# Attention and expert stages of one transformer layer: another order at the beginning, in the pairs' turn and between the stages

## Chip, cores and metric

The kernel runs on one NeuronCore of a Trainium2 chip. Its five engines work side by side: TensorE (PE, with its weight loads PEld), VectorE (DVE), ScalarE (ACT), GpSimd (POOL) and SyncE (SP), which issues most DMAs. The metric is the device time of one execution in microseconds, as a median of runs.

## What is computed

64 batches of 128 tokens of width 128 pass through cross attention (16 heads of depth 8, 120 keys) and then through a shared feed-forward network and 2 of 8 experts for each token, all in f32. Cut to what matters:

```python
x = x + xattn(layernorm(x), ctx, ctx, Wq, bq, Wk, bk, Wv, bv, Wo, bo)   # softmax(q k / sqrt(8)) v, then Wo
h = layernorm(x)
def swiglu(h, gate_up, down):                    # inner width 938
    g, u = split(h @ gate_up.T, 2)
    return (silu(g) * u) @ down.T
out = swiglu(h, shared_gate_up, shared_down)
probs = softmax(h @ gate_weight.T)
top_p, sel = top_k(probs, 2)
cw = one_hot_sum(top_p / (sum(top_p) + 1e-8), sel)
for e in range(8):
    out = out + cw[:, e] * swiglu(h, experts_gate_up[e], experts_down[e])
return x + out
```

## The kernel before

Every engine has a program of its own, written out by hand, and semaphores order them. An engine does its instructions strictly in the written order, so where a step stands in that order sets what is queued behind it.

The first stage treats the batches in 32 pairs. `pairs_of` runs `body` for pairs 0 and 1, a loop over pairs 2 to 29, and pairs 30 and 31. In the turn of pair n an engine does the attention of pair n, the inputs, queries, keys and first scores of pair n + 1, and the shared network of pair n - 1, whose 8 steps (`gate_up`, `silu_of`, `hidden_of`, `down`) are placed between the attention's steps. A `gate_up` step is six products of 256 columns, as each operand is split into a high and a low part; `up_high_of` (ScalarE) and `up_low_of` (VectorE) do that split for the weights, in four pieces. For the softmax the row maxima of the scores are needed: VectorE reduces them (`maximum`), GpSimd splits them into `spread` (`max_split`, L358 and L360), TensorE transposes that (`max_transposed`, L953), ScalarE copies it to `maxT`, and TensorE subtracts it within `scores_transposed`. The bank that takes the transposes for the first batch of a pair also takes the transposes of the second norm (`x2T`, L999).

ScalarE uses Exp in the attention and SiLU in the network. A one-element activation, `table_cue`, makes it load the other function table ahead of need; in `body` the one for SiLU stands behind `oT_out`, the copy of the attention's output.

`rank`, `router_pick` and `router_rows` find for each token its two experts and a row in each expert's region; GpSimd's `rows_out` scatters the tokens' normed rows there by four indirect DMAs a pair. At the end of the stage 8 DMAs put blank rows behind each region.

The second stage goes over 71 tiles of 256 rows, each of one expert. Which expert and which rows a tile has is in two tables, `expert_i` and `row_i`, which VectorE works out in 12 small dependent steps (L853 to L865) after the last rank; SP reads them with `value_load` for each tile's loads (`load_rows`, `load_up`, `load_down`). TensorE transposes a tile's rows (`rowsT`, L1162), then does its 8 steps; meanwhile ScalarE and VectorE split the next tile's weights. GpSimd adds the results to the output by indirect DMAs.

At the beginning SP issues x of pair 0, `shape_consts` (identity, masks, numbers and the blank rows), the keys' input, the small weights, the bias row, pair 1's inputs, and then the weights of the shared network and of expert 0. PE, ACT, DVE and POOL wait for all three constant loads. VectorE then does the bias sum `bo_all` (after a product on TensorE), the first norms of pairs 0 and 1, the queries, the maxima of pair 0 and the low split of the shared weights. Expert 0's weights are split in the turn of pair 0, the last four pieces of `body` there that no other pair has.

Of the kernel before, what the change touches and what calls it, by code (L numbers as in the profile page):

```python
# [3 lines left out]
F32 = mybir.dt.float32  # L4
# [8 lines left out]
P = 128  # L13
# [30 lines left out]
N_CONSTS = 3  # L44
ZEROS_AT = 6

SHAPE_CONSTS = [P, IN_GROUP, P, EXPERTS, EXPERTS, TILES_B, BLANKS * ROW, 2]
# [3 lines left out]
def build(nc, t):  # L51
# [3 lines left out]
    with ExitStack() as ctx:  # L55
# [11 lines left out]
        def columns(packed, widths):  # L67
# [4 lines left out]
        routed = nc.dram_tensor("routed_rows", [EXPERTS * REGION + SPARE * WIDE, ROW], F32, kind="Internal").ap()  # L72
# [3 lines left out]
        ident, head_mask, before32, iota8, first_row, tile_nos, zero_rows, token_bits = columns(shape_consts, SHAPE_CONSTS)  # L76
        tile_no, token_of = tile_nos[0:1, :], token_bits.bitcast(I32)
        before = sb("before", [P, P], BF16)
# [73 lines left out]
        past = sb("past", [1, TILES_B, EXPERTS])  # L152
        expert_f, skip_f = sb("expert_f", [1, TILES_B]), sb("skip_f", [1, TILES_B])
# [19 lines left out]
            "consts_loaded", "shared_loaded", "zeroed", "consts_ready", "minus_ones_ready", "bo_done", "bo_ready", "shared_high_done", "shared_low_done",  # L173
# [34 lines left out]
        def _(sp):  # L208
# [7 lines left out]
            sp.dma_start(shape_consts[:], t["shape_consts"]).then_inc(s["consts_loaded"], 16)  # L216
            load_ctx(0, 0)
            sp.dma_start(small_weights[:], t["small_weights"]).then_inc(s["consts_loaded"], 16)
            sp.dma_start(bo[:], t["row_bias"].partition_broadcast(P)).then_inc(s["consts_loaded"], 16)
            load_x(1, 1)  # L220
            load_ctx(1, 1)
            sp.dma_start(up_raw[1][:], t["up_all"][EXPERTS, :, :]).then_inc(s["shared_loaded"], 16)
# [3 lines left out]
            sp.dma_start(down_tile[0][:], t["down_all"][0, :, :]).then_inc(s["down_loaded0"], 16)  # L226

            def body(n, p, half, number):
# [13 lines left out]
                if number == 1:  # L242
                    sp.wait_ge(s["consts_loaded"], 16 * N_CONSTS)
                    for k in range(SPARE):
                        sp.dma_start(routed[EXPERTS * REGION + k * WIDE:EXPERTS * REGION + (k + 1) * WIDE, :]
                                     .rearrange("(n p) r -> p n r", p=P),
                                     zero_rows.rearrange("p (n r) -> p n r", r=ROW)[:, 0:HALVES, :]).then_inc(s["zeros_stored"], 16)
                    sp.dma_start(out[TOKENS:TOKENS + WIDE, :].rearrange("(n p) d -> p n d", p=P),
                                 zero_rows.rearrange("p (n r) -> p n r", r=ROW)[:, 0:HALVES, 0:D]).then_inc(s["zeros_stored"], 16)
# [4 lines left out]
            for e in range(EXPERTS):  # L254
                tail = sp.value_load(tail_i[0:1, e:e + 1], min_val=0, max_val=EXPERTS * REGION - BLANKS * P)
                sp.dma_start(routed[bass.ds(tail, BLANKS * P), :].rearrange("(n p) r -> p n r", p=P),
                             zero_rows.rearrange("p (n r) -> p n r", r=ROW)).then_inc(s["tails_stored"], 16)
# [5 lines left out]
            def load_rows(turn, slot, first=False):  # L263
                tile = turn * UNROLL + slot
                if not first:
                    wait_apart(sp, s["added"], 16 * HALVES * (tile - (UNROLL - 1)))
                row = sp.value_load(row_i[0:1, bass.ds(tile, 1)], min_val=0, max_val=EXPERTS * REGION + SPARE * WIDE - WIDE)
# [3 lines left out]
            def load_up(turn, slot, first=False):  # L271

                tile, n = turn * UNROLL + slot, slot % 2
                if not first:
                    wait_apart(sp, s["low_ready"], 4 * (tile - 1))
# [990 lines left out]
```

## Time and profile before

| | us |
|---|---|
| median of 3 runs (lowest to highest) | 1403.37 (1403.12 to 1406.22) |
| the profiled execution | 1406.72 |
| its span | 1404.9 |
| TensorE busy in the span | 1348.3 (96%) |
| VectorE, ScalarE, GpSimd busy | 1016.1, 825.7, 497.7 |

The span runs from the first to the last instruction of the trace; a window of it is named by microseconds from its start. The granted clock is that of TensorE, as a share of 2.4 GHz; a busy TensorE at half of it does half the work. The pairs run up to about 725 us, the tiles from about 745 us on.

### The profile page before, as it was taken

How to read it: one execution, taken by the hardware profiler on the slowest of the kernel's cores; microseconds unless marked ns; L12 is line 12 of the kernel's file. 1: busy time of each engine (PE TensorE's matmuls, PEld its weight loads, DVE VectorE, ACT ScalarE, POOL GpSimd, SP SyncE). 2: the span in 40 equal slices, each digit the busy share in tenths (PEclk: the TensorE clock that was granted, in tenths of full speed). 3: DMA queues.
4: the chain of work that ended last, by engine and by line, in shares of the span. 5: the costliest groups of instructions: out<-in, count | busy, mean ns of one | idle time of the engine just before them, and what ended most of it. 6: DMA issues, size and time to landing. Idle time of an engine off the chain costs nothing.

```text
span 1404.9 us, 41934 instructions
## 1 busy us (share of the span) xinstructions
PE 1348.3 (96%) x14187; PEld 1235.3 (88%) x14187; DVE 1016.1 (72%) x2917; ACT 825.7 (59%) x1794; POOL 497.7 (35%) x695
## 2 busy tenths in 40 slices
PE   5799999999999999999888999999999999999997
PEld 3688888888888888888778999999999999999997
DVE  4677777777777778777656777777777777777775
ACT  3566565665665656656454555555655556555553
POOL 1234434434344344343331333333333333333333
PEclk9899999999999999999998999999999999999999
DMA  3210110101101001010045767666766666666763
GB/s 132 52 34 24 37 29 26 35 24 33 31 24 37 30 26 35 24 33 24 18 86 183 198 188 199 191 185 195 198 188 197 197 186 191 197 194 188 200 191 60
DMA packets 93474, 151.77 MB, mean 108 GB/s; under 512 B 9600, under 2 KB 72704, under 8 KB 93440
## 3 DMA queue, kind: packets, MB, share of 16 engines
q1 hardware_dynamic: 68896, 133.48, 30.9%
q0 software_dynamic: 24544, 17.84, 7.5%
q8 instruction: 20, 0.33, 0.1%
q14 instruction: 14, 0.11, 0.0%
HBM read 126.07 MB, written 25.21 MB: 108 GB/s over the span
## 4 chain that ended last, share of the span: by engine, by line
PE 69%; POOL 9%; DVE 8%; issue 7%; ACT 3%; DMA 1%; POOLq 0%; DVEq 0%; ACTq 0%; SPq 0%
PE scores L916 31%; PE b_y L1038 14%; PE ring L1038 9%; PE ring L916 9%; POOL routed_rows L382 8%; DVE q_masked L617 3%; PE ring L953 2%; PE ring L972 2%; PE ring L1162 1%; ACT L540 1%; DVE row_to L730 1%; PE ring L999 1%; POOL spread L360 1%; POOL spread L358 1%; DVE xn L610 0%
## 5 line engine op out<-in xcount | busy, mean ns | idle before, releaser
L418 POOL DMA_INDIRECT out_rows<-weighted,rows_in x142 | 220.7, 1554 | 445.8 <-DVE weighted L884 399.3
L916 PE MATMUL scores<-x_high,up_high 128*128 128x256 f32 (+1 forms) x1080 | 353.1, 327 | 1.0 <-DVE x_low L872 1.0
L571 ACT ACTIVATE silu<-scores 128x256 f32<-128x256 f32 x497 | 191.0, 384 | 219.5 <-PE scores L916 219.5
L735 DVE TENSOR_TENSOR hiddenT<-scores,silu 128x256 f32<-128x256 f32 x504 | 212.5, 422 | 135.4 <-ACT silu L571 129.6
L916 PE MATMUL scores<-x_low,up_high 128*128 128x256 f32 (+1 forms) x1080 | 305.0, 282 | 0.0
L916 PE MATMUL scores<-x_high,up_low 128*128 128x256 f32 (+1 forms) x1080 | 304.6, 282 | 0.0
L1038 PE MATMUL b_y<-down_tile,hiddenT 128*128 128x128 f32 x1904 | 296.8, 279 | 4.5 <-DVE hiddenT L735 3.6
L1038 PEld LDWEIGHTS b_y<-down_tile,hiddenT 128*128 128x128 f32 x1904 | 252.8, 191 | 22.5 <-issue 18.2
L916 PEld LDWEIGHTS scores<-x_high,up_high 128*128 128x128 f32 (+1 forms) x1080 | 205.0, 190 | 1.4 <-issue 1.4
L916 PEld LDWEIGHTS scores<-x_low,up_high 128*128 128x128 f32 (+1 forms) x1080 | 205.3, 190 | 0.0
L916 PEld LDWEIGHTS scores<-x_high,up_low 128*128 128x128 f32 (+1 forms) x1080 | 203.1, 188 | 0.0
L382 POOL DMA_INDIRECT routed_rows<-rows,row_to x128 | 127.0, 992 | 197.6 <-DVE row_to L730 165.5
L754 DVE TENSOR_TENSOR up_low<-up_raw,up_high 128x476 fp32r<-128x476 f32 (+1 forms) x284 | 184.4, 650 | 13.6
L502 ACT ACTIVATE up_high<-up_raw 128x476 fp32r<-128x476 f32 (+1 forms) x284 | 167.8, 592 | 0.0
L625 DVE TENSOR_REDUCE row_max<-scores 128x8 f32<-128x960 f32 x128 | 147.0, 1150 | 13.8 <-PE scores L916 13.7
L916 PE MATMUL ring<-x_high,up_high 128*128 128x256 f32 (+1 forms) x465 | 150.9, 325 | 0.0
L735 DVE TENSOR_TENSOR hiddenT<-ring,silu 128x256 f32<-128x256 f32 x217 | 92.1, 425 | 80.7 <-ACT silu L488 80.3
L1038 PE MATMUL ring<-down_tile,hiddenT 128*128 128x128 f32 x980 | 148.9, 274 | 0.0
L456 ACT ACTIVATE probsT<-scores 120x1024 f32<-120x1024 f32 x128 | 127.2, 1021 | 33.3 <-PE scores L916 32.6
L488 ACT ACTIVATE silu<-ring 128x256 f32<-128x256 f32 x217 | 82.8, 382 | 87.6 <-PE ring L916 84.3
L916 PE MATMUL ring<-x_high,up_low 128*128 128x256 f32 (+1 forms) x465 | 131.2, 282 | 0.0
L916 PE MATMUL ring<-x_low,up_high 128*128 128x256 f32 (+1 forms) x465 | 131.0, 282 | 0.0
(145 smaller groups left out, 2272.3 us busy)
## 6 DMA issues: line engine op xcount, KB each, us to landing
up_raw<-in_up_all SPq DMA_DIRECT2D x72, 949.0 KB, 5.0
down_tile<-in_down_all SPq DMA_DIRECT2D x72, 512.0 KB, 8.4
rows_in<-routed_rows SPq DMA_DIRECT2D x71, 130.0 KB, 2.8
x_in<-in_x SPq DMA_DIRECT2D x32, 128.0 KB, 2.3
out_rows<-out_tile SPq DMA_DIRECT2D x32, 128.0 KB, 1.8
ctxT<-in_ctxT SPq DMA_DIRECT2D x32, 120.0 KB, 2.1
out_rows<-weighted,rows_in POOLq DMA_INDIRECT x142, 5.0
routed_rows<-shape_consts SPq DMA_DIRECT2D x8, 260.0 KB, 6.0
```

What stands on the lines that cost most here:

```text
L382: pool.indirect_dma_start(routed[:, :], bass.IndirectOffsetOnAxis(row_to[b][k][:, 0:1], 0), rows[:, b, k, :], None).then_inc(s["scattered" ...
L418: pool.indirect_dma_start(out[:, :], bass.IndirectOffsetOnAxis(rows_in[slot][:, h, AT_TOKEN:].bitcast(I32), 0), weighted[slot % 2][:, h, : ...
L456: act.activation(probsT[b][:, columns_], scores[0:KEYS, columns_], ACT.Exp, scale=DEPTH ** -0.5)\
L488: ins = act.activation(silu[step % 4][:], bank_[:, 0:WIDE], ACT.Silu)
L502: act.activation(up_high[n][:, pieces[piece]], up_raw[n][:, pieces[piece]], ACT.Copy).then_inc(s["high_ready"], 1)
L571: ins = act.activation(silu[step % 4][:], bank_[:, 0:WIDE], ACT.Silu)
L617: dve.scalar_tensor_tensor(q_masked[p][:, b, :, :], b_q[:, b * P:(b + 1) * P].unsqueeze(1).broadcast_to([D, IN_GROUP, P]), bq, head_mask.u ...
L625: dve.tensor_reduce(row_max[b][:, half * 8:(half + 1) * 8].rearrange("p (g j) -> p g j", j=IN_GROUP), banks[:, :, 0:IN_GROUP * KEYS].rearr ...
L735: ins = dve.tensor_tensor(hiddenT[step % 4][:], bank_[:, WIDE:2 * WIDE], silu[step % 4][:], ALU.mult)
L754: dve.tensor_tensor(up_low[n][:, pieces[piece]], up_raw[n][:, pieces[piece]], up_high[n][:, pieces[piece]], ALU.subtract)\
L916: return pe.matmul(o_, l_, r_, start=start, stop=stop)
L1038: last = pe.matmul(to[:, h * D:(h + 1) * D], hidden_[:, h * P:(h + 1) * P], down[:, step * D:(step + 1) * D], start=step == 0 and h == 0, ...
```

## The change

It has six parts.

- The constants are loaded in another order and waited for one by one. The blank rows get a tile and a load of their own, issued last. SP waits for the small weights before it issues the large loads. VectorE takes the norm of pair 0 first; the bias product stands behind the first scores on TensorE, the bias sum ahead of the first maximum on VectorE, the norm of pair 1 behind the first maxima. ScalarE splits the shared weights ahead of its first copies of maxima.
- TensorE does 12 products of a tile of zeros (512 columns, bf16) before its first work, and 14 before the first tile's rows.
- The splits of expert 0's weights move from pair 0 to pair 31.
- In `body`, `max_transposed(after, 0)` stands behind `gate_up` 3, `silu_of` 3 ahead of `maxT_out`, and the SiLU table's cue ahead of `oT_out`.
- After the last pair, `gate_up` 3 stands ahead of `down` 0; VectorE computes the tables only after the last hidden step and the shared output.
- Tiles 0 to 7 are the first tiles of experts 0 to 7, so their loads need no table. Expert 1's weights are loaded in the turn of pair 1, expert 2's as soon as expert 0's are split. The tables have 63 entries to work out instead of 71.

The diff, cut:

```diff
@@ constants
-        ident, head_mask, before32, iota8, first_row, tile_nos, zero_rows, token_bits = columns(shape_consts, SHAPE_CONSTS)
+        ident, head_mask, before32, iota8, first_row, tile_nos, token_bits = columns(shape_consts, SHAPE_CONSTS)
+        blank_rows = sb("blank_rows", [P, BLANKS, ROW])
+        awake = sb("awake", [P, BANK], BF16)
@@ SP
             load_x(0, 0)
-            sp.dma_start(shape_consts[:], t["shape_consts"]).then_inc(s["consts_loaded"], 16)
+            sp.dma_start(shape_consts[:], t["shape_consts"]).then_inc(s["shape_loaded"], 16)
+            sp.dma_start(small_weights[:], t["small_weights"]).then_inc(s["weights_loaded"], 16)
             load_ctx(0, 0)
-            sp.dma_start(small_weights[:], t["small_weights"]).then_inc(s["consts_loaded"], 16)
-            sp.dma_start(bo[:], ...)
             load_x(1, 1)
+            sp.dma_start(bo[:], ...)
             load_ctx(1, 1)
+            sp.wait_ge(s["weights_loaded"], 16)
...
+            sp.dma_start(blank_rows[:], t["blank_rows"]).then_inc(s["blanks_loaded"], 16)
@@ SP, body, number == 1
+                    sp.wait_ge(s["shared_low_done"], 4)
+                    sp.dma_start(up_raw[1][:], t["up_all"][1, :, :]).then_inc(s["up_loaded1"], 16)
@@ SP, between the stages
             store_last(PAIRS - 2)
-            sp.wait_ge(s["tables_ready"], 1)
-            load_up(0, 1, True)
+            first_up(2)
             sp.wait_ge(s["zeros_stored"], 16 * (SPARE + 1))
             sp.wait_ge(s["scattered"], 16 * TOP * BATCHES)
             for slot in range(UNROLL):
-                load_rows(0, slot, True)
+                sp.dma_start(rows_in[slot][:], routed[slot * REGION:slot * REGION + WIDE, :] ...)
             store_last(PAIRS - 1)
-            load_up(0, 2)
-            load_down(0, 1, True)
...
+            first_down(1)
+            first_up(3)
...
+            sp.wait_ge(s["tables_ready"], 1)
@@ ACT, body
+                act.activation(table_cue[:], minus_half[:, 0:1], ACT.Silu)
                 oT_out(n)
-                act.activation(table_cue[:], minus_half[:, 0:1], ACT.Silu)
...
-                if first:
-                    for piece in range(4):
-                        up_high_of(0, 0, piece, None)
                 if not first:
                     silu_of(n - 1, 2)
+                if not first:
+                    silu_of(n - 1, 3)
+                if last:
+                    up_high_of(0, 0, 0, None)
                 if not last:
                     maxT_out(n + 1, 0)
                 if not first:
-                    silu_of(n - 1, 3)
                     silu_of(n - 1, 4)
+                if last:
+                    up_high_of(0, 0, 1, None)
@@ ACT, beginning
             v_out(0, 0)
+            for piece in range(4):
+                split_high(piece)
             for b in range(2):
                 maxT_out(0, b)
-            for piece in range(4):
-                split_high(piece)
@@ DVE, body
                 norm2_apply(n, p, first)
-                if first:
-                    for piece in range(4):
-                        up_low_of(0, 0, piece)
+                if last:
+                    up_low_of(0, 0, 0)
@@ DVE, beginning
+            stats_of_x(0, 0, 0)
+            slots_set(0)
+            norm1_apply(0, 0)
...
+            q_out(0, 0)
...
             dve.tensor_tensor(bo_all[:], b_wo[:, 0:D], bo[:], ALU.add).then_inc(s["bo_ready"], 1)
-            for n in range(2):
-                stats_of_x(n, n, 0)
-                norm1_apply(n, n)
-            q_out(0, 0)
-            for b in range(2):
-                for part_ in range(2):
-                    maximum(0, b, part_)
+            for part_ in range(2):
+                maximum(0, 0, part_)
+            stats_of_x(1, 1, 0)
+            for part_ in range(2):
+                maximum(0, 1, part_)
+            norm1_apply(1, 1)
+            slots_set(1)
@@ DVE, after the pairs
-            for step in range(3):
+            for step in range(2):
                 hidden_of(PAIRS - 1, step, score_bank[step % 4])
             router_rows(PAIRS - 1)
-            for step in range(3, 5):
+            for step in range(2, STEPS):
                 hidden_of(PAIRS - 1, step, score_bank[step % 4])
+            shared_out(PAIRS - 1, (PAIRS - 1) % 2)
...
-            for step in range(5, STEPS):
-                hidden_of(PAIRS - 1, step, score_bank[step % 4])
-            shared_out(PAIRS - 1, (PAIRS - 1) % 2)
@@ PE
+            def keep_awake(times):
+                for _ in range(times):
+                    pe.matmul(ring[2][:], awake[:, 0:P], awake[:], start=True, stop=True)
@@ PE, body
                     scores_of(after, 1 - p, 1)
-                    max_transposed(after, 0)
                 if not first:
                     pe.wait_ge(s["hidden_done"], STEPS * b4 + 3)
                     gate_up(b4, 1 - p, 3)
+                if not last:
+                    max_transposed(after, 0)
+                if not first:
                     down(b4, 2)
@@ PE, beginning and between the stages
-            mm(b_wo[:, 0:D], bv_wide[:], wo).then_inc(s["bo_done"], 1)
+            pe.wait_ge(s["awake_ready"], 1)
+            keep_awake(WARM_UP)
...
             scores_of(0, 0, 0)
+            mm(b_wo[:, 0:D], bv_wide[:], wo).then_inc(s["bo_done"], 1)
...
             rank(n)
+            gate_up(n, p, 3, score_bank[3])
             down(n, 0)
-            gate_up(n, p, 3, score_bank[3])
...
+            keep_awake(WARM_BETWEEN)
             rowsT(0, 0)
```

## Rows read from the trace of the kernel before

**Rows 1.** Busy time by stretches: start:end, length, busy of each engine, granted clock, DMA.

```profile
0.00:700.00 700.00, 663.01 (x8272) 555.23 (x8272) 520.47 (x1757) 424.13 (x834) 265.42 (x533) 0.99 0.12 36
...
770.00:1385.00 615.00, 615.00 (x5320) 615.00 (x5320) 449.88 (x1013) 363.99 (x876) 209.56 (x135) 1.00 0.68 191
```

**Rows 2.** Waits of TensorE, 100 to 640 us: waited for, total, times, longest.

```profile
PE ring L953 <- POOL spread L360: 9.0, 25, 0.4
```

**Rows 3.** Timeline of the beginning: start, duration, engine, line, operation, idle before and releaser.

```profile
8.64 0.48 DVE L601 BATCH_NORM_STATS2 stats<-x_in 128x6 f32<-128x128 f32 x2
...
11.47 0.66 PE L925 MATMUL ring<-shape_consts,xn 128*128 128x128 f32 x2 [3.14 <-DVE xn L610]
...
21.93 1.11 PE L953 MATMUL ring<-shape_consts,spread 128*128 128x128 f32 x4
...
26.11 2.08 PE L916 MATMUL scores<-q_masked,kT 32*120 32x512 f32 x8
```

**Rows 4.** DMA issues up to 12 us: count, size each, median us from issue to landing.

```profile
up_raw<-in_up_all SPq DMA_DIRECT2D x2, 949.0 KB, 8.3
...
small_weights<-in_small_weights SPq DMA_DIRECT2D x1, 261.5 KB, 3.5
x_in<-in_x SPq DMA_DIRECT2D x2, 128.0 KB, 3.2
```

**Rows 5.** Timeline of the first pair's end.

```profile
42.42 2.33 DVE L754 TENSOR_TENSOR up_low<-up_raw,up_high 128x476 fp32r<-128x476 f32 x4
...
46.59 1.12 PE L953 MATMUL ring<-shape_consts,spread 128*128 128x128 f32 x4 [3.53 <-POOL spread L360]
```

**Rows 6.** Busy time by stretches, two stretches at the lower clock.

```profile
44.00:53.00 9.00, 6.41 (x40) 3.92 (x40) 3.98 (x16) 4.37 (x8) 3.16 (x9) 0.50 0.00 0
...
740.00:750.00 10.00, 5.38 (x25) 4.71 (x24) 2.35 (x5) 2.13 (x5) 0.00 (x0) 0.50 0.89 270
```

**Rows 7.** Timeline of the passage from the pairs to the tiles.

```profile
733.84 0.14 DVE L853 SCALAR_TENSOR_TENSOR count_i<-next_row,shape_consts 1x8 int32<-1x8 f32 x1
...
734.35 0.95 POOL L382 DMA_INDIRECT routed_rows<-rows,row_to  x1 [0.30 <-issue]
...
738.27 0.22 DVE L865 SCALAR_TENSOR_TENSOR row_i<-shape_consts,skip_f 1x71 int32<-1x71 f32 x1
...
744.45 0.69 PE L1162 MATMUL ring<-shape_consts,rows_in 128*128 128x128 f32 x2 [3.60 <-DMA rows_in<-routed_rows]
...
746.16 0.55 PE L916 MATMUL scores<-x_high,up_high 128*128 128x256 f32 x1 [1.02 <-DVE x_low L872]
...
746.51 0.42 PE L916 MATMUL scores<-x_low,up_high 128*128 128x256 f32 x1
...
746.73 0.41 PE L916 MATMUL scores<-x_high,up_low 128*128 128x256 f32 x1
```

**Rows 8.** Timeline of one pair's turn, pair 30.

```profile
688.86 0.39 ACT L444 ACTIVATE v_heads<-ring 120x256 f32<-120x256 f32 x1
...
689.81 0.60 ACT L461 ACTIVATE oT<-ring 128x512 f32<-128x512 f32 x1 [0.56 <-PE ring L972]
...
690.42 1.28 ACT L518 ACT_TABLE_LOAD   x1
...
691.58 0.60 PE L981 MATMUL ring<-shape_consts,oT 128*128 128x128 f32 x4
691.72 0.20 ACT L518 ACTIVATE table_cue<-minus_half 128x1 f32<-128x1 f32 x1
...
695.40 1.17 PE L916 MATMUL scores<-kT,q_masked 32*128 32x120 f32 x32
...
697.31 0.36 PE L916 MATMUL ring<-x_high,up_high 128*128 128x256 f32 x1
...
698.11 0.61 PE L1038 MATMUL b_y<-down_tile,hiddenT 128*128 128x128 f32 x4
```

**Rows 9.** DMA issues from 724 to 745 us.

```profile
routed_rows<-rows,row_to POOLq DMA_INDIRECT x4, 2.3
```

## What the change is predicted to do

> **What bounds the kernel now.** I read the busy time by stretches first [rows 1]. From 770 us to 1385 us TensorE is busy in every microsecond at the full granted clock: the expert tiles are bound by its instruction stream, and the change touches nothing in their steady turn. Up to 700 us it is idle for 700 - 663 = 37 us, and between the two lies the passage from one stage to the other. So there are four places to win: the beginning, the first pair, the turn of each pair, and the passage from the pairs to the tiles. The waits of TensorE, then the timeline of each place, say what ends last there.
>
> In the pairs' turn one wait remains: the transposes of the maxima (L953) stand still for GpSimd's `spread`, 9.0 us in 25 turns, 0.36 us each [rows 2]. In the beginning TensorE starts its first input transpose at 11.47 us and the first pair's transposed scores at 26.11 us; VectorE reaches the statistics of x only at 8.64 us [rows 3], though x takes 3.2 us from issue to landing [rows 4]. In the first pair TensorE stands for 3.53 us behind VectorE's 2.33 us of weight splitting [rows 5], and the clock is granted at 0.50, the lower of its two levels (1.2 of 2.4 GHz), from 44 to 53 us [rows 6]. In the passage the first expert rows are transposed at 744.45 us, and the first expert product starts at 746.16 us [rows 7], at the lower clock [rows 6].
>
> **The beginning.** What is removed from the path: the common wait for all constants, the bias product and its addition ahead of the statistics, the second pair's statistics ahead of the first maxima, and the 260 KB of blank rows (128 x 520 numbers) in the first block of constants, which now come last. VectorE has only two small memsets ahead of x. From the start of the statistics to the transpose of xn it took 11.47 - 8.64 = 2.8 us [rows 3]; with x issued first, at about 0.7 us, and there at 3.1 us if nothing else is under way (3.9 us by its row), xn is ready at 5.9 us. The weights are issued third, at some 1.7 us; with the 3.5 us that they took they are there at 5.2 us [rows 4]. What is added: 12 products of zeros of 512 columns. No such product is in the trace. The nearest rows are products of 256 columns, the second and third of the first expert tile, 0.22 us apart at the lower clock [rows 7], so about 0.43 us each, 12 x 0.43 = 5.1 us from about 1.1 us: done at 6.2 us if all run slowly, about 5 us if the second half is fast. The first transpose starts at 6.2 us, 5.3 us earlier. From there to the first pair it was 14.6 us, all at the lower clock: the page shows its first 30 us as granted 1.00, but the four transposes of the maxima take 1.11 us at 21.93 us [rows 3], as long as the 1.12 us at 46.59 us in the stretch granted 0.50 [rows 5, 6]. At the full clock the two input groups, the queries and the first scores save about 1.8 us. VectorE gives 0.9 us back, as the constants' copies and the bias addition now stand ahead of the first maximum. GpSimd now does the second norm and the biased x (about 1.8 us) behind the first maxima, but VectorE's maxima of the second half run meanwhile. The scalar engine's four splits of the shared weights now stand ahead of its maxima copies; they wait for 949 KB and 512 KB, which should land near 14 us, as the first took 8.3 us from its issue [rows 4], against a need at 17.7 us. So the pair starts at 26.1 - 5.3 - 1.8 + 0.9 = 19.9 us: **-6.2 us**. Bounds: -4 us (weights or shared weights land late, all at the lower clock) and -8.6 us (the clock stays high through the light work up to the pair).
>
> **The first pair.** Four splits on VectorE (2.33 us) and four on ScalarE leave it. VectorE's next maximum, and with it GpSimd's `spread` and the transposes at 46.59 us, come earlier by 2.2 us [rows 5]. **-2.2 us.** The clock had fallen by 44 us [rows 6]; with the stall down from 3.5 us to 1.3 us it may hold, which would shorten the 9 us at the lower level by another 2.4 us. I don't count on that, as little TensorE work lies in either stretch. Bounds -1 and -4.6. The load of expert 1's weights now starts in pair 1 and needs only `up_raw[1]` free; its queue, SP's, is late for nothing there.
>
> **The turn of each pair.** `max_transposed(after, 0)` moves behind `gate_up` step 3. That step needs step 2's hidden values, long done, and takes 698.11 - 697.31 = 0.80 us; the scores end at 695.40 + 1.17 = 696.57 us [rows 8], so the transposes would start near 697.4 us, and `spread` was there 0.36 us after the scores [rows 2], at 696.9 us. The wait is covered with 0.5 us to spare. 30 turns x 0.36 us = **-10.8 us**. What is late next: the maxima's copy on ScalarE comes 0.4 us later and stands behind `silu` 3, and the transposes of xn2 wait for it (they share a bank); two gate_up and down groups lie between, about 0.7 us more than it needs. VectorE gets hidden 3 about 0.8 us earlier, where it waited. Bounds: 0, if another engine's wait takes the same place at once, and -13 us, if the one long stall of this wait becomes shorter too.
>
> ScalarE's function table load moves ahead of `oT`. It was begun at 690.42 us, right at the end of `oT` (689.81 + 0.60), and took 1.28 us; the next activation began 0.02 us after it [rows 8]. Placed after the V copy (688.86 + 0.39 = 689.25 us) it ends at 690.53 us, `oT` at 691.26 us, and the transposes of the heads, queued behind `gate_up` 0, start at 691.58 us: hidden with 0.3 us to spare, worth nothing in a turn. In the last pair, where no next pair's work covers it, `oT`'s followers gain about 0.6 us. The Trainium skill (ScalarE: Activation LUTs, What ACT_TABLE_LOAD costs) gives 2.66 us for a switch, load and drain together; by that the new place would not be hidden, which is the slower rival below. The row of the load and its neighbours shows no such drain.
>
> **The last pair and the passage.** The last pair takes the eight splits of tile 0 (2.33 / 4 = 0.6 us each on VectorE [rows 5], about as much on ScalarE) between its SiLUs and hidden steps. Most fall into time in which both engines wait for TensorE; by my estimate one and a half of them delay its last hidden step, 0.9 us, and the table order gives 0.6 us back: +0.3 us. Then the rank stands ahead of `gate_up` 3, which fills most of TensorE's wait for `rank_read`; hidden 5 to 7 no longer stand behind the tables (733.84 to 738.49 us on VectorE, 12 steps, 4.65 us), so the last `down` ends near 735.5 us, where before it could not begin ahead of 738.5 [rows 7]. (From the rank near 728.3 us, an estimate: gate_up 3 to 6 with four downs at 0.80 and 0.45 us, 5.0 us, the short step 7 0.4, four more downs 1.8.) SP no longer waits for the tables, reads no table value, and the weights' 949 KB go ahead of the rows. The rows are then released by the last scatter alone: issued at 734.35 us [rows 7], landing 2.3 us later [rows 9], about 736.8 us; the read of 130 KB should take no longer than the 3.2 us of x's 128 KB in the crowded beginning [rows 4], say 3.0, so 739.8 us in place of 744.45. The 14 products of zeros (0.80 us for six of 256 columns at the full clock [rows 8], so 0.27 us each: 3.7 us) end at 739.2 us, just before. The tables, shorter by an eighth in their four long steps, now run behind the shared output, 736.1 to 740.4 us, and `x_low` of tile 0 is queued behind them: it would have run at about 740.6 us. Three things so end within 1 us of each other, and the first expert product starts near 741.1 us, 746.16 - 741.1 = 5.1 us earlier. At the full clock it saves half of the 3.8 us in which products ran at the lower one, from 746.16 to 750 us [rows 6, 7]: -1.9 us. The +0.3 is mostly hidden behind the scatters, which wait for the rank; I take -5.0 with it, together **-6.9 us**. Bounds: -2 us (lower clock while the zeros run) and -8.5 us.
>
> **Sum.** -6.2 - 2.2 - 10.8 - 6.9 = -26.1 us. The profiled execution took 1406.7 us (span 1404.9), 3.3 us over the median of the three runs; against its own time the sum gives 1380.6 us, against the median, which I take, 1403.4 - 26.1 = **1377 us**. The tail after the last tile stays.
>
> **The rivals.**
> *The clock holds* at its full level from the first zeros through the first maxima and pair 1: another -2.3 and -2.4 us, 1372.5 us. For it: less idle time. Against it: few products in that stretch, and the clock at 0.50 from 740 us on, where TensorE had little to do [rows 6].
> *The turn gives nothing*: the 0.36 us reappears at the transposes of xn2 or at `pv`. 1388 us. Against it: the slack above, and a TensorE that is nearly always busy.
> *The zeros hold the passage up*: the clock is low when they start, 14 x 0.43 = 6.0 us from 737.3 us, rows read at 743.3: 3.8 us worse, 1381 us.
> *The zeros don't lift the clock*, so that the change doesn't do what its name says: 1.5 us lost in the beginning, the 3.8 us of the rival before and 2 us of a slow first tile: 1384.5 us.
> *Slower, by one mechanism*: the table load in front of `oT` delays the heads in every pair. Here `oT` stands behind a switch; if that held ScalarE for twice the load's row, 2.56 us, `oT` would end at 692.54 us and the heads start 1.05 us late, 30 x 1.05 = 31.5 us: 1408.5 us. It turns the result from 26.1 / 30 = 0.87 us of delay per turn on. Against it: the load began at the end of `oT` and the next activation followed at once [rows 8].
>
> **How the numbers follow.** Forecast 0.45; clock holds 0.17; no gain in the turn 0.12; zeros hold up 0.10; zeros don't lift 0.07; slower 0.04; mixtures beyond these 0.05. The range from 1369 to 1390 us takes in the first five with the bounds of the unknown terms, but for both extremes at once. A measurement of this kernel can tell about 0.3%, 4.2 us, from no change: faster by more 0.93, within 0.03, slower 0.04.
>
> **What would show it.** First transpose of xn near 6 us, transposed scores of pair 0 near 20 us; no wait at L953's successor, and a pair's turn shorter by 0.36 us; heads still right behind `gate_up` 0; last `down` near 5 us earlier relative to the last pair, first expert product 5 us earlier and at the full clock. A new wait before the heads, the transposes of xn2 or `pv` in each turn would make the prediction wrong most, since the turn carries 10.8 of the 26.1 us.

## The result and the profile after

| | before | after |
|---|---|---|
| median (lowest to highest) of 6 runs each, us | 1406.51 (1403.12 to 1409.78) | 1372.4 (1371.08 to 1375.13) |
| ratio, 95% interval | | 0.9762 (0.9743 to 0.9781) |
| profiled execution, its span | 1406.72, 1404.9 | 1371.08, 1369.2 |

Faster by 34.1 us where 26 were forecast; 1372.4 us lies inside the range and 4.6 us under the forecast. That is closer than the gain was: the forecast starts from a median of 1403.4 us, and six runs of the kernel before have one of 1406.5, so 3.1 of the 8.0 us by which the gain was too small are covered by luck. To see where it went, both spans are cut at the same six events, each the start of a TensorE instruction: the transposed scores of pair 0 and of pair 1, `gate_up` 0 in the turns of pair 1 and of pair 31, the first product of the first expert tile, and the end. The turn of the pairs is the fourth stretch.

| stretch, us | before | after | difference | forecast |
|---|---|---|---|---|
| beginning, to pair 0 | 26.11 | 19.30 | -6.8 | -6.2 |
| pair 0 | 22.18 | 20.55 | -1.6 | -2.2 |
| pair 1, to `gate_up` 0 | 10.36 | 9.79 | -0.6 | 0 |
| 30 turns, to pair 31 | 652.42 | 633.38 | -19.0 | -10.8 |
| last pair and passage | 35.09 | 29.27 | -5.8 | -5.0 |
| tiles | 658.74 | 656.91 | -1.8 | -1.9 |
| sum: the span | 1404.90 | 1369.20 | -35.7 | -26.1 |

Five of six are within 1 us of their terms. The sixth holds nearly the whole miss.

**The beginning.** Timeline of the changed kernel (start, duration, engine, line, operation, idle before and what ended it):

```profile
3.03 0.49 DVE L624 BATCH_NORM_STATS2 stats<-x_in 128x6 f32<-128x128 f32 x2 [2.08 <-DMA x_in<-in_x]
...
6.03 0.38 PE L964 MATMUL ring<-shape_consts,xn 128*128 128x128 f32 x2
...
8.92 1.17 PE L950 MATMUL scores<-kT,q_masked 32*128 32x120 f32 x32 [0.49 <-DVE q_masked L640]
...
13.12 2.08 PE L950 MATMUL scores<-kT,q_masked 32*128 32x120 f32 x32 [2.62 <-issue]
...
16.18 1.08 PE L992 MATMUL ring<-shape_consts,spread 128*128 128x128 f32 x4 [0.97 <-POOL spread L372]
...
19.30 1.22 PE L950 MATMUL scores<-q_masked,kT 32*120 32x512 f32 x4
```

The statistics start at 3.03 us instead of 8.64, the first transpose at 6.03 instead of 11.47 [rows 3]. The first scores take 1.17 us, the second ones, the same 32 products, 2.08, and the transposes of the maxima 1.08: between 9 and 13 us the clock went back to its lower level. The windows of the same kernel say so (granted clock: the third number from the end):

```profile
0.00:8.00 8.00, 6.25 (x20) 2.83 (x21) 2.73 (x12) 2.41 (x5) 2.81 (x12) 1.00 0.67 185
...
14.00:21.00 7.00, 5.00 (x44) 3.17 (x40) 5.54 (x10) 1.94 (x4) 2.31 (x7) 0.50 0.27 97
...
33.00:42.00 9.00, 7.22 (x58) 4.89 (x54) 5.72 (x17) 3.45 (x7) 2.99 (x10) 0.50 0.66 140
```

The 1.00 of the first window can't be read so: there the zeros start 0.43 us apart up to 5.5 us, while those between the stages, at the full clock, take 0.23 us each. So near the start the durations decide.

**Pair 0.** The transposes that stood 3.53 us [rows 5] now stand 0.96 us:

```profile
38.15 1.12 PE L992 MATMUL ring<-shape_consts,spread 128*128 128x128 f32 x4 [0.96 <-POOL spread L372]
```

**The turn.** Two loads of the SiLU table, one pair apart, first in the kernel before, then in the changed one:

```profile
123.60 1.28 ACT L518 ACT_TABLE_LOAD   x1
...
145.23 1.28 ACT L518 ACT_TABLE_LOAD   x1
```

```profile
111.36 1.28 ACT L528 ACT_TABLE_LOAD   x1
...
132.43 1.28 ACT L528 ACT_TABLE_LOAD   x1
```

A turn went from 21.60 to 21.07 us (means over 24 and 25 turns), 0.53 us and not 0.36. From 100 to 640 us the changed kernel has no wait left of TensorE for `spread`. The prediction took the wait of the products [rows 2]. The row of the weight loads of the same transposes, in the waits of the kernel before, has a larger number:

```profile
PEld ring L953 <- POOL spread L360: 13.6, 25, 0.6
```

13.6 us / 25 = 0.54 us a turn. That it is nearly what went is a coincidence, as the turns show when they are cut at the same products. From the last scores ahead of the transposes to `down` 2 a turn took 2.74 us before and takes 2.35 now: 0.39 us, close to the 0.36 of the products. Another 0.10 us went between `down` 3 and the transposes of xn2 (the second norm), which start 0.54 us behind it before and 0.44 now; no row of the waits holds it, as the gap is so short. The remaining 0.05 is the table's place (0.03, below) and small change. One turn before, then one of the changed kernel:

```profile
305.06 0.59 DVE L660 TENSOR_SCALAR xn<-x,mv,rstd 128x128 f32<-128x128 f32 x2
...
305.26 0.65 PE L1038 MATMUL b_y<-down_tile,hiddenT 128*128 128x128 f32 x4
...
305.80 0.41 PE L999 MATMUL ring<-shape_consts,xn 128*128 128x128 f32 x2
```

```profile
288.88 0.60 DVE L683 TENSOR_SCALAR xn<-x,mv,rstd 128x128 f32<-128x128 f32 x2
...
289.96 0.38 PE L1038 MATMUL ring<-shape_consts,xn 128*128 128x128 f32 x2
```

VectorE makes xn2 right behind hidden 3. Before, it is done at 305.65 us and the transposes start 0.15 us later; now it is done 0.48 us ahead of them.

**The passage.**

```profile
706.32 0.71 PE L1077 MATMUL b_y<-down_tile,hiddenT_rest 128*128 128x128 f32 x4
...
707.09 2.97 PE L958 MATMUL ring<-awake 128*128 128x512 bf16 x13
...
710.36 0.44 PE L1210 MATMUL ring<-shape_consts,rows_in 128*128 128x128 f32 x2 [0.30 <-DMA rows_in<-routed_rows]
...
711.59 0.21 DVE L905 SCALAR_TENSOR_TENSOR row_i<-shape_consts,skip_f 1x63 int32<-1x63 f32 x1
711.74 0.41 DVE L909 TENSOR_TENSOR x_low<-ring,x_high 128x256 fp32r<-128x256 f32 x1
...
712.29 0.36 PE L950 MATMUL scores<-x_high,up_high 128*128 128x256 f32 x1 [1.49 <-DVE x_low L909]
```

The last `down` no longer waits for the tables. The zeros (13 of 14 are recorded) end at 710.06 us, 0.3 us before the rows are there, so they hold nothing up. After the rows, the last table step and `x_low` behind it set the first product at 712.29 us; `x_high` was ready at 711.21, so `x_low` started 0.5 us late for the tables. In e7, which takes it ahead of their last two steps, the first product comes 1.54 us behind the rows in place of 1.93. In the tiles the clock is full from the first product on (below).

### The profile page after: what moved, and what is told of

Read it like the earlier page. It is cut to its first block, busy times and chain, and to the rows that moved or that the text cites. A ratio compares the mean times of both kernels' runs of the same rounds, so it can differ in the third digit from the quotient of the medians.

```text
span 1369.2 us, 41941 instructions
## 1 busy us (share of the span) xinstructions
PE 1342.3 (98%) x14212; PEld 1229.7 (90%) x14213; DVE 1013.9 (74%) x2919; ACT 824.6 (60%) x1795; POOL 495.1 (36%) x696
## 4 chain that ended last, share of the span: by engine, by line
PE 95%; ACT 1%; DVE 1%; issue 1%; POOL 1%; DMA 0%; POOLq 0%; DVEq 0%; ACTq 0%
PE scores L950 39%; PE b_y L1077 18%; PE ring L950 18%; PE ring L1077 9%; PE ring L1011 5%; PE ring L992 2%; PE ring L1210 1%; PE ring L1020 1%; PE ring L1026 1%; ACT probsT L467 1%; PE ring L1038 1%; PE ring L964 0%; PE ring L958 0%; POOL routed_rows L394 0%; PE b_y L950 0%
## 5 line engine op out<-in xcount | busy, mean ns | idle before, releaser
L1077 PE MATMUL b_y<-down_tile,hiddenT 128*128 128x128 f32 x1904 | 293.2, 277 | 0.0
L777 DVE TENSOR_TENSOR up_low<-up_raw,up_high 128x476 fp32r<-128x476 f32 (+1 forms) x284 | 185.1, 652 | 13.6
L1077 PEld LDWEIGHTS ring<-down_tile,hiddenT 128*128 128x128 f32 x980 | 130.7, 191 | 0.0
```

Source lines behind the costliest of these rows:

```text
L777: dve.tensor_tensor(up_low[n][:, pieces[piece]], up_raw[n][:, pieces[piece]], up_high[n][:, pieces[piece]], ALU.subtract)\
L1077: last = pe.matmul(to[:, h * D:(h + 1) * D], hidden_[:, h * P:(h + 1) * P], down[:, step * D:(step + 1) * D], start=step == 0 and h == 0, ...
```

## Experiments

All kernels side by side, by the stretches of the table above, one profiled execution each. `after_again` is the changed kernel a second time. A ratio is taken against the kernel before on the same chip, with a median of 1407.52 us beside e1 to e4, 1405.68 beside e5 to e7, and 1406.48 beside e8, e9 and the two repeats.

| us | beginning | pair 0 | pair 1 | 30 turns | passage | tiles |
|---|---|---|---|---|---|---|
| before | 26.11 | 22.18 | 10.36 | 652.42 | 35.09 | 658.74 |
| e1 | 28.33 | 22.58 | 9.93 | 652.39 | 35.48 | 658.39 |
| e2 | 25.85 | 22.85 | 10.70 | 652.75 | 33.56 | 659.49 |
| e9 | 25.44 | 22.54 | 10.07 | 652.71 | 34.11 | 658.93 |
| e8 | 28.47 | 22.17 | 10.47 | 635.70 | 35.49 | 658.70 |
| after | 19.30 | 20.55 | 9.79 | 633.38 | 29.27 | 656.91 |
| after_again | 19.93 | 20.67 | 9.79 | 636.32 | 29.37 | 658.52 |
| e3 | 21.39 | 20.95 | 9.82 | 635.02 | 29.38 | 656.84 |
| e4 | 19.76 | 20.43 | 9.79 | 636.48 | 29.26 | 658.88 |
| e5 | 18.98 | 23.38 | 9.80 | 633.59 | 28.76 | 658.49 |
| e6 | 19.92 | 20.43 | 9.79 | 633.58 | 30.72 | 656.96 |
| e7 | 17.63 | 18.65 | 8.65 | 633.82 | 28.95 | 657.00 |
| e7_again | 18.00 | 18.64 | 8.65 | 634.88 | 28.91 | 656.82 |

The old beginning takes 25.4 to 28.5 us from one execution to another with the same instructions; the changed one 19.0 to 19.9 (without e3 and e7, which alter it).

### Which move shortens the turn: e1, e2, e8, e9

Two theories first: that the move on TensorE does all of it, the wait being as long as the row of the weight loads has it (W), or that it does 0.36 us and ScalarE's moves the other 0.17 (S). e1 is the kernel before with one edit:

```diff
                     scores_of(after, 1 - p, 1)
-                    max_transposed(after, 0)
                 if not first:
                     pe.wait_ge(s["hidden_done"], STEPS * b4 + 3)
                     gate_up(b4, 1 - p, 3)
+                if not last:
+                    max_transposed(after, 0)
+                if not first:
                     down(b4, 2)
```

> The kernel before with one edit: in the pairs' turn TensorE does the transposes of the first maxima behind gate_up 3. The turn took 21.59 us before and 21.06 us after, 0.53 us less where the prediction had 0.36. Theory W (the wait is as long as the row of the weight loads shows it, 0.54 us a turn, and the matmul row only models its end): a turn of 21.06 us, no wait left ahead of the transposes, about 16 us in 30 turns and up to 3 us more from the one long stall of GpSimd, 1387 to 1391 us against 1406.5. Rival S (0.36 us from this move, 0.17 us from ScalarE's two moves): a turn of 21.23 us, about 1393 to 1396 us.

Measured: 1408.14 us, ratio 1.0009 (0.9995 to 1.0024). The wait at L953 is gone, and the turn is 21.70 us, 0.10 longer. (Its 30 turns still add up to those of the kernel before, as the clock held in pair 29: granted 1.00 from 640 to 690 us, where the kernel before has 0.93; see the turn in the next section.) The waits of e1, 100 to 640 us, and its timeline in one turn show where it went:

```profile
PEld b_y L1038 <- DVE hiddenT L735: 11.6, 25, 0.5
...
PE b_y L1038 <- DVE hiddenT L735: 6.6, 25, 0.3
```

```profile
327.83 0.60 PE L953 MATMUL ring<-shape_consts,spread 128*128 128x128 f32 x4
...
328.47 0.60 ACT L449 ACTIVATE maxT<-ring 128x512 fp32r<-128x512 f32 x1 [2.95 <-PE ring L953]
...
328.96 0.38 ACT L488 ACTIVATE silu<-ring 128x256 f32<-128x256 f32 x1
...
329.37 0.42 DVE L735 TENSOR_TENSOR hiddenT<-ring,silu 128x256 f32<-128x256 f32 x1 [1.07 <-ACT silu L488]
...
329.85 0.71 PE L1038 MATMUL b_y<-down_tile,hiddenT 128*128 128x128 f32 x4 [0.27 <-DVE hiddenT L735]
```

The transposes come later, so ScalarE's copy of the maxima does (328.47 us), and `silu` 3 is queued behind it (328.96). VectorE makes hidden 3 from it at 329.37, and `down` 3 stands for that.

e2 is the kernel before with ScalarE's two moves:

```diff
-                oT_out(n)
                 act.activation(table_cue[:], minus_half[:, 0:1], ACT.Silu)
+                oT_out(n)
...
                     silu_of(n - 1, 2)
+                    silu_of(n - 1, 3)
                 if not last:
                     maxT_out(n + 1, 0)
                 if not first:
-                    silu_of(n - 1, 3)
                     silu_of(n - 1, 4)
```

> The kernel before with ScalarE's two moves alone: SiLU of step 3 ahead of the copy of the maxima, and the SiLU table's load ahead of oT. Theory W: the turn stays at 21.59 us, since the heads' transposes are queued behind gate_up 0, which ends later than oT; 0.6 us in the last pair; same time as before within 0.1%. Rival S: a turn of 21.42 us, some 5 us less. Rival D (a switch of tables holds ScalarE for 2.66 us with its drain): oT ends 1 us behind the place of the heads' transposes, a turn of 22.6 us, some 30 us more.

Measured: 1407.0 us, ratio 0.9995 (0.9982 to 1.0008), turn 21.60 us. The old wait stays, 9.8 us in 25 turns at L953.

Neither W nor S holds alone. The next two ask whether the moves of the transposes and of `silu` 3 belong together, or whether the table's place is needed too (T). e8 is e1 with `silu` 3 moved as in e2; e9 is e1 with the table's load moved as in e2.

> Kernel before with two moves alone: the transposes of the maxima behind gate_up 3, and silu 3 ahead of the copy of the maxima. Theory W+S (the two belong together: with the PE move alone the wait goes from L953 to the down products, because silu 3 stands behind a copy that now comes later): a turn of 21.06 us as in the changed kernel, no wait at the down products, and 16 to 19 us less in all, near 1389 us. Theory T (the table load's place is needed too): a turn of at least 21.3 us, no more than 8 us gained.

> Kernel before with the other two moves: the transposes of the maxima behind gate_up 3, and the Silu table's load ahead of oT. Theory W+S: the wait at the down products stays as with the PE move alone, a turn near 21.65 us, within 3 us of the kernel before. Theory T: a turn near 21.1 us and some 16 us less.

Measured: e8 1389.93 us, ratio 0.9877 (0.986 to 0.9894), 16.6 us under the kernel before; its turn is 21.10 us and no wait for hidden 3 or `spread` is left. e9 1405.56 us, ratio 0.9997 (0.9987 to 1.0006), turn 21.68, with e1's two waits unchanged (6.6 and 11.6 us in 25).

e8's timeline beside e1's: `silu` 3 runs 0.20 us after the transposes began, ahead of the copy, and hidden 3 is done at 321.86 us, 0.56 us before `down` 3 starts.

```profile
320.82 0.60 PE L953 MATMUL ring<-shape_consts,spread 128*128 128x128 f32 x4
321.02 0.38 ACT L488 ACTIVATE silu<-ring 128x256 f32<-128x256 f32 x1 [2.52 <-PE ring L916]
...
321.44 0.42 DVE L735 TENSOR_TENSOR hiddenT<-ring,silu 128x256 f32<-128x256 f32 x1
321.46 0.60 ACT L449 ACTIVATE maxT<-ring 128x512 fp32r<-128x512 f32 x1
...
322.42 0.61 PE L1038 MATMUL b_y<-down_tile,hiddenT 128*128 128x128 f32 x4
```

So two moves that are worth nothing apart are worth 0.50 us a turn together, 15 us in 30 turns; e8's other 1.6 us lie outside its usual turns. The table's place gives 0.03: 21.70 to 21.68 (e1 to e9), 21.10 to 21.07 (e8 to after). Where the time of a turn goes, as means of the turns from 100 to 640 us, each piece from the start of one group of products to the start of the next:

| us | before | e2 | e1 | e8 | after |
|---|---|---|---|---|---|
| last scores to `down` 2 | 2.74 | 2.77 | 2.35 | 2.35 | 2.35 |
| `down` 2 to `down` 3 | 1.16 | 1.16 | 1.59 | 1.16 | 1.16 |
| `down` 3 to the transposes of xn2 | 0.54 | 0.54 | 0.60 | 0.44 | 0.44 |

The wait at L953 costs 0.39 us, between the 0.36 of the products' row and the 0.54 of the weight loads'. The wait at `down` 3 in e1 costs 0.43, between 0.26 (6.6 / 25) and 0.46 (11.6 / 25). A late hidden 3 costs another 0.10 to 0.16 at the transposes of xn2.

### The zeros: e3, e4 and the changed kernel again

```diff
-WARM_UP, WARM_BETWEEN = 12, 14
+WARM_UP, WARM_BETWEEN = 0, 14
```

That is e3, without the first zeros; e4 has 12 and 0, so none between the stages.

> The changed kernel without the 12 products of zeros at the beginning. Pair 0's transposed scores started at 19.30 us with them. Theory: the new order is worth most of the 6.8 us and the zeros only lift the clock up to about 10 us: without them the first transposes start at 5.7 us in place of 6.03 but the inputs, queries and first scores run at the lower clock, pair 0 starts at about 20.5 us, total +1.2 us. Rival: the zeros are worth nothing or cost their 0.3 us, since the clock has fallen again before the pair starts: 19.0 to 19.3 us.

Measured: 1374.96 us, ratio 0.9771 (0.9748 to 0.9794). Pair 0 starts at 21.39 us, 1.5 to 2.4 us later than in the five executions with the same beginning and the zeros (after, after_again, e4, e5, e6). Timeline of e3:

```profile
5.71 0.66 PE L964 MATMUL ring<-shape_consts,xn 128*128 128x128 f32 x2 [5.71 <-DVE xn L633]
...
9.79 2.08 PE L950 MATMUL scores<-kT,q_masked 32*128 32x120 f32 x32
```

The first scores take 2.08 us, where they take 1.17 in all five executions with the zeros; the first transposes take 0.66, against 0.38 to 0.63.

> The changed kernel without the 14 products of zeros ahead of the first tile's rows. TensorE then stands from 707 us to 710.3 us. Theory: the first rows and the first expert product start at the same times (710.36 and 712.29 us), but the clock falls in the gap and about the first 4 us of the tile run at the lower level: +1.9 us behind it. Rival: the clock holds over this gap and nothing changes; or the zeros held the rows up, and the first product starts earlier.

Measured: 1374.09 us, ratio 0.9763 (0.9739 to 0.9786), which the medians do not tell from the changed kernel; the stretches show where it differs. The passage is as long as with them (29.26 and 29.27 us), the tiles take 658.88 us. The windows of e4 ahead of and in the first tile:

```profile
713.72:715.72 2.00, 0.69 (x2) 0.32 (x3) 1.79 (x4) 0.38 (x1) 0.00 (x0) 0.50 0.99 218
715.72:717.32 1.60, 1.60 (x7) 1.60 (x8) 0.00 (x0) 0.00 (x0) 0.00 (x0) 0.50 0.77 237
```

The lower level is there before the first product. But the zeros do not always prevent it. The same windows of the changed kernel, first the execution above, then the second one:

```profile
710.29:712.29 2.00, 0.44 (x3) 0.23 (x3) 1.78 (x4) 0.38 (x1) 0.00 (x0) 1.00 0.88 213
712.29:713.89 1.60, 1.60 (x14) 1.60 (x15) 0.20 (x1) 0.62 (x2) 0.00 (x0) 1.00 0.86 260
```

```profile
714.08:716.08 2.00, 0.44 (x2) 0.23 (x3) 1.79 (x4) 0.38 (x1) 0.00 (x0) 1.00 0.97 220
716.08:717.68 1.60, 1.60 (x11) 1.60 (x12) 0.20 (x1) 0.62 (x2) 0.00 (x0) 0.79 0.84 226
717.68:719.28 1.60, 1.60 (x9) 1.60 (x9) 1.43 (x4) 1.13 (x3) 0.00 (x0) 0.50 0.22 90
```

> The changed kernel itself, to stand beside e7 on one chip: 1372 to 1374 us.

Measured: 1373.05 us (1371.29 to 1376.46). In this execution TensorE does the same 0.44 us of work in the 2 us behind the zeros, and the clock falls just as the first product starts; tiles 658.52 us. In e5 it fell too (658.49), in e3 and e6 it held. So the 1.9 us came in three executions of five with these zeros. Without them it fell in the one execution of e4, which is too little to show that the zeros made the difference.

### Splits and tables put back: e5, e6

e5 is the changed kernel with the eight splits of expert 0's weights back in pair 0, four behind `o_fullT_out` on ScalarE and four behind `norm2_apply` on VectorE, as before.

> The changed kernel with the eight splits of expert 0's weights back in pair 0's turn. In the changed kernel pair 0 takes 39.85 - 19.30 = 20.55 us to pair 1's transposed scores, 1.6 us less than before, and from pair 31's first gate_up to the first expert product it takes 29.27 us. Theory (VectorE's four low splits stand on pair 0's path, in the last pair they cost little): pair 0 22.5 to 22.9 us, the passage 28.5 to 29.0 us, total +1.6 to +2.0 us. Rival (the work only moved, the last pair pays as much as pair 0 gained): passage 27.2 us, total within 0.3 us.

Measured: 1374.82 us, ratio 0.9784 (0.9769 to 0.9799). Pair 0 takes 23.38 us, 2.8 more, and the old idle time of 3.53 us [rows 5] is back to the digit:

```profile
40.66 1.12 PE L982 MATMUL ring<-shape_consts,spread 128*128 128x128 f32 x4 [3.53 <-POOL spread L372]
```

The passage gets 0.5 us shorter: that is what the splits cost in the last pair. The expectation had pair 0 at 22.5 to 22.9 us.

e6 is the changed kernel with the tables' twelve steps ahead of hidden 5 to 7 again.

> The changed kernel with VectorE's tables computed ahead of the last three hidden steps, as before. Theory (both orders put the 4.3 us of tables on the path, but ahead of the hidden steps TensorE's last downs and the zeros behind them wait too): last down about 3 us later, near 710 us, the zeros end near 713 us, first expert product near 714.2 us in place of 712.29, total +1.9 us. Rival (the rows bind, the place of the tables doesn't matter): 712.3 us or earlier, as the low half of x no longer stands behind them: 711.8 us.

Measured: 1374.39 us, ratio 0.9778 (0.9763 to 0.9793); the passage 30.72 us, 1.45 more. Hidden 5 starts where the last table step ends, and TensorE stands 2.46 us for it:

```profile
707.97 0.21 DVE L904 SCALAR_TENSOR_TENSOR row_i<-shape_consts,skip_f 1x63 int32<-1x63 f32 x1
708.11 0.74 DVE L758 TENSOR_TENSOR hiddenT<-scores,silu 128x256 f32<-128x256 f32 x2
...
708.57 1.16 PE L1079 MATMUL b_y<-down_tile,hiddenT 128*128 128x128 f32 x8 [2.46 <-DVE hiddenT L758]
```

### More zeros, and `x_low` earlier: e7

e7 is the changed kernel with zeros in the waits of the beginning and of pair 0, into the free bank of `b_y`, and `x_low` of tile 0 ahead of the tables' last two steps. Pair 0 has five such places, with 2, 4, 2, 3 and 5 products; the first is shown:

```diff
             mm(b_wo[:, 0:D], bv_wide[:], wo).then_inc(s["bo_done"], 1)
+            keep_awake(10, b_y)
...
+            keep_awake(4, b_y)
             max_transposed(0, 0)
+            keep_awake(4, b_y)
...
+                if first:
+                    keep_awake(2, b_y)
                 heads_of(n)
...
+            x_low_of(0, 0)
             made_step(dve.tensor_reduce(skip_f[:], past[:], AX.X, ALU.add))
```

> The changed kernel with further products of zeros wherever TensorE waits in the beginning and in pair 0 (10, 4 and 4 ahead of the first pair, 2, 4, 2, 3 and 5 in its turn), and with the low half of tile 0's rows ahead of the last two steps of the tables. Theory (the clock falls because TensorE has too little to do there, and zeros count as work): full clock up to pair 1, pair 0 starts at 18 us in place of 19.3, pair 1 at 36 in place of 39.85 us, first expert product 0.5 us earlier relative to the pairs; total -4 us, about 1368 us. Rival (zeros in short bursts don't hold it): the clock falls as before and the bursts, twice as long at the lower level, add 1 to 3 us.

Measured: 1368.16 us, ratio 0.9731 (0.9718 to 0.9744). To tell it from the changed kernel, both ran once more on one chip:

> The kernel with more zeros in the beginning and the first pair, and x_low ahead of the tables' last two steps, once more beside the changed kernel. If the earlier beginning carries through (pair 1 3.6 us earlier, the passage 0.3 us shorter): 3.5 to 5 us below the changed kernel. If the difference of the first time was one between chips: within 1 us of it.

Measured: 1367.74 us (1365.75 to 1369.41), ratio 0.9723 (0.9707 to 0.9738), against 1373.05 and 0.9763 (0.9748 to 0.9778): 5.3 us less, every run below every run of the changed kernel. Windows of e7:

```profile
14.00:21.00 7.00, 5.57 (x48) 2.73 (x46) 6.41 (x14) 3.93 (x7) 2.23 (x7) 1.00 0.27 98
...
33.00:42.00 9.00, 7.61 (x78) 4.14 (x78) 5.77 (x28) 6.32 (x12) 3.31 (x9) 1.00 0.26 85
```

The clock holds through the two stretches in which it was 0.50 in the changed kernel, and the first three stretches are 4.7 us shorter (49.64 to 44.93). Zeros and `x_low` were not tried apart; the passage, where `x_low` acts, is 0.3 to 0.5 us shorter.

e7 is the best kernel of this study.

## Why the prediction was right, and where it was wrong

**What bounds the kernel, and the order of the terms:** right. The steady turn of the tiles did not change, and all of the gain lies in the four places named.

**Beginning, -6.2:** measured -6.8 in the profiled pair; as the old beginning varies by 3 us, the sum is better held than it deserves. Its parts: the first transpose near 6.2 us (6.03), pair 0 near 19.9 us (19.30 and 19.93). The zeros were priced for the clock they would give back, 1.8 us; e3, one execution, shows 1.5 to 2.4.

**First pair, -2.2:** right in size. 20.4 to 21.0 us in the five executions with the new first pair, where the five with the old one have 22.2 to 22.9, and e5 gives it back. The clock fell again there, from 33 to 42 us; the forecast did not count on its holding.

**The turn, -10.8:** the step that failed, in two points. The term was mis-sized: 30 x 0.36 us, while a turn got 0.53 us shorter, 30 x 0.53 = 16 us. The wait at L953 itself was priced nearly right (0.39); the prediction put at nothing that hidden 3 comes earlier, which gave 0.10 us at the transposes of xn2, and the table's place, which gave 0.03. And the step says that the wait is "covered with 0.5 us to spare" by the move on TensorE, with `silu` 3 counted only as a delay of the maxima's copy. e1 showed that without the move of `silu` 3 the wait only moves on to `down` 3: "VectorE gets hidden 3 about 0.8 us earlier, where it waited" was not a side gain but the condition. The rival *the turn gives nothing* has this mechanism; e1 is its case, mostly at `down` 3, which it did not name, and for 0.06 us at the transposes of xn2, which it did.

The rest of the -19.0 is the clock. In pair 29 the second of GpSimd's scatters starts over 3 us late, in both kernels (last section), and TensorE stands for the `spread` behind it. The products behind that stall, in the kernel before, the changed one, and the changed one again:

```profile
672.84 1.12 PE L953 MATMUL ring<-shape_consts,spread 128*128 128x128 f32 x4 [3.19 <-POOL spread L360]
```

```profile
648.62 0.66 PE L992 MATMUL ring<-shape_consts,spread 128*128 128x128 f32 x4 [2.34 <-POOL spread L372]
```

```profile
649.50 1.11 PE L992 MATMUL ring<-shape_consts,spread 128*128 128x128 f32 x4 [2.52 <-POOL spread L372]
```

At 1.12 and 1.11 us the clock has fallen, at 0.66 it has held. The 30 turns took 633.4 to 633.8 us where it held (after, e5, e6, e7), 634.9 and 635.0 where it was down for a shorter time (e7_again, e3), and 636.3 and 636.5 where it fell as before (after_again, e4): 636.32 - 652.42 = -16.1 us is the turn alone, -19.0 holds 2.9 us of clock that not every execution has. The prediction's bound, "-13 us, if the one long stall of this wait becomes shorter too", had the place and not the size.

**Passage, -6.9 in all:** right in sum. -5.8 to the first product (forecast -5.0) and -1.8 in the tiles (-1.9). Of its three ends within 1 us, the tables were the last, as worked out, by 0.5 us. Against e6, which has the old place of the tables, their new place is worth 1.45 us; that the rest of the gain lies in the rows read without the tables is argued, not shown, as no run puts that back alone. The SiLU table's new place is worth the 0.6 us counted from `gate_up` 0 in the turn of pair 31 to the first `gate_up` of that pair's own network (13.0 and 12.8 us in e2 and e9, 13.6 in before, e1 and e8); the whole passage is 1.0 to 1.9 us shorter in e2 and e9, and what adds the rest was not traced. What the prediction missed is that the clock is full in the first tile only in some executions with the zeros.

**Table load ahead of `oT` (the slower rival):** fell. e2's turn is 21.60 us like before, and in the last pair `oT` follows the load and its one-element activation at once:

```profile
682.41 1.28 ACT L528 ACT_TABLE_LOAD   x1
...
683.71 0.20 ACT L528 ACTIVATE table_cue<-minus_half 128x1 f32<-128x1 f32 x1
...
683.82 0.58 ACT L472 ACTIVATE oT<-ring 128x512 f32<-128x512 f32 x1
```

The load takes 1.28 us and the next activation begins 0.02 us after it. The Trainium skill (ScalarE: Activation LUTs, What ACT_TABLE_LOAD costs) counts 2.66 us for load and drain; the runs here show no drain, and the trace decides.

**The other rivals.** *The clock holds*: it did not in the changed kernel, but its price was right in sum, 2.3 + 2.4 us against the 4.7 us by which e7 shortens the first three stretches. *The zeros hold the passage up*: no, 13 took 2.97 us, 0.23 each. *The zeros don't lift the clock*: in the beginning they do; in the passage the clock held with them in three executions of five.

## What to carry to other kernels

When a wait is priced, read the weight loads' row beside the products' row as its bounds (what went lay between them in both cases here), and then look for gaps too short to have a row: cutting two turns at the same products finds them. When an instruction moves behind another, follow its reader's queue too: the copy that it feeds came later, and what stood behind that copy took the wait over, so that two moves, each worth nothing, were worth 16.6 us together (e8), 15 of them in the turns. Fill TensorE's waits with products that nothing waits for, up to the real work: that was most of e7's 5.3 us, while between the stages the light work behind the last zeros left the clock to chance.

## What the runs showed of the hardware beyond that

The same program, with the same gap, came out at either level of the clock: 0.44 us of work in the 2 us ahead of the first product, then 1.00 in one execution and 0.79, then 0.50 in the other. The Trainium skill (TensorE: Matmul & The Clock Gate, What's actually happening) says of the warm-up at a kernel's start that it varies from run to run. The traces here agree: behind the same 12 products of zeros the first transposes start at 5.68 us in e5 and at 6.37 in `after_again`. They show the same in the middle of a kernel. This and the stall in pair 29 explain 4.5 of the 5.4 us between the two spans of the changed kernel (1369.2 and 1374.6).

GpSimd pauses once before an indirect DMA, in the turn of pair 29, for over 3 us, though nothing that the profile shows holds it (here in the second execution of the changed kernel):

```profile
645.40 0.97 POOL L394 DMA_INDIRECT routed_rows<-rows,row_to  x1 [3.38 <-issue]
```

It was there in all 13 profiled executions, before the second scatter in the turn of pair 29 each time, 3.15 to 3.60 us long. Its cause was not tried.
